# Output chain and feed-forward block of each batch placed inside the next batch's attention

### Which function is being tuned?

```python
# adapter, weights made for each batch b
dWd = ((h @ Wdd.T + bdd) * 0.1).reshape(B, 128, 256);  dWu likewise
x = x + relu(x @ (Wd + dWd).T + bd) @ (Wu + dWu).T + bu
# attention, 16 heads of 16
y = gamma_a * rmsnorm(x) + beta_a
q, k, v = split(y @ Wq.T), split(y @ Wk.T), split(y @ Wv.T)
x = x + alpha_a * (softmax(0.25 * q @ k.T) @ v -> rows) @ Wo.T
# feed-forward block, 1024 hidden columns
y = gamma_f * rmsnorm(x) + beta_f
x = x + alpha_f * ((silu(y @ gate_w.T) * (y @ hidden_w.T)) @ out_w.T + out_b)
```

### What does the change do?

Chain and block of batch b become stages at given score positions t (0 to 63) of batch b+1's attention; the last batch's run alone behind it. The scores alternate between two banks instead of three; gate and hidden product share bank 5 there, with single instead of double buffers for the activations, while the run alone keeps two of each. Maxima of a batch's first eight heads run in the previous batch's attention (positions 38 to 62), the rest in its own (from position 4). V is made and copied by halves of eight heads instead of by halves of rows. ScalarE takes two of the four bf16 casts of each q, k split that VectorE did. The hardware loops are written out.

```diff
-        FFN_BANK = (3, 7)
+        FFN_BANK = (2, 3)
+        SCORE_BANK = (4, 6)
...
+        def maxima_of(a, more):
+            if a == 0:
+                table = {t: [(0, e) for e in some] for t, some in spread(ORDER[NFIRST:NENT - 1], 0, 30).items()}
+            else:
+                table = {t: [(0, e) for e in some] for t, some in spread(ORDER[HALF + 1:NENT - 1], 4, 30).items()}
+                table[1] = [(0, ("turn", 1))]
+            table[31] = [(0, ("turn", 3))]
+            if more:
+                table.update({t: [(1, e) for e in some] for t, some in spread(ORDER[:HALF], 38, 63).items()})
+            return table
...
-        MID = ["bank_left", "uturn3", "outp0", "unorm3", "va0", "va1", "va2", "va3", "outp1", "vcopy0", "vcopy1", "xtwo", "before0",
-               "back_sum", "before1", "back_rows", "before2", "back_low", "gate0", "before3", "hid0", "before4"]
+        FFN = ["gate0", "hid0"]
         for f in range(1, FC):
-            MID += [f"gate{f}", f"before{2 * f + 3}", f"hid{f}", f"before{2 * f + 4}"]
-        MID += ["ffn_out", "step0", "result", "step1"]
+            FFN += [f"gate{f}", f"outc{f - 1}", f"hid{f}"]
+        FFN += [f"outc{FC - 1}"]
+        FRONT_AT = {9: ["xT"], 11: ["xcopy"], 13: ["xsplit"], 17: ["down"], 19: ["relu"], 22: ["up", "resid", "squares"],
+                    25: ["sum", "rroot"], 27: ["rows", "scale", "affine", "split"], 31: ["qk0", "qksplit0"],
+                    34: ["qk1", "qksplit1"]}
+        BACK_AT = {1: ["uturn3", "outp0", "unorm3"], 5: ["outp1"], 7: ["xtwo", "outp_left"], 11: ["back_sum"],
+                   13: ["back_rows"], 14: ["back_low"]}
...
+            if back:
+                first, last = (37, 62) if more else (18, 62)
+                for i, n in enumerate(FFN):
+                    put(first + (last - first) * i // len(FFN), "back", n)
+                put(62, "back", "ffn_out")
+                put(63, "back", "result")
...
+                def stacks(f, half):
+                    if f >= 1:
+                        sp.wait_ge(score_ready, 64 * f - 32 + 32 * half)
...
+                    for g in (1, 2, 3):
+                        turn(a, g)
+                    if more:
+                        parts(a + 1, 0)
+                        stacks(a + 1, 0)
+                        parts(a + 1, 1)
+                        if a < B - 2:
+                            load(a + 2)
+                        turn(a + 1, 0)
+                        stacks(a + 1, 1)
+                    if a >= 1:
+                        store_out(a - 1)
...
-                    if t >= 3:
-                        pe.wait_ge(exp_done, 64 * b + t - 2)
-                    pe.matmul(ps[:, 4 + t % 3, :], kst[0:KALL, 4 * g + j, kt * P:(kt + 1) * P], qst[0:KALL, 4 * g + j, :],
+                    if 64 * b + t >= 2:
+                        pe.wait_ge(exp_done, 64 * b + t - 1)
+                    pe.matmul(ps[:, SCORE_BANK[t % 2], :], kst[0:KALL, 4 * g + j, kt * P:(kt + 1) * P], qst[0:KALL, 4 * g + j, :],
...
+                def s_gate(b, more, f):
+                    if f == 0 and more:
+                        pe.wait_ge(v_copied, 2 * b + 5)
+                    if more is None:
+                        ffn_in(b, f, gw, 4, gate_ready, silu_done, f)
+                    else:
+                        ffn_in(b, f, gw, 5, gate_ready, act_ready, f)
+                def s_hid(b, more, f):
+                    if more is None:
+                        ffn_in(b, f, hw, 5, hid_ready, act_ready, f)
+                    else:
+                        ffn_in(b, f, hw, 5, hid_ready, silu_done, f + 1)
...
+                    for t in range(4 * STEPS):
+                        s, j = divmod(t, 4)
+                        score(a, s, j)
+                        for next_, entry in table.get(t, ()):
+                            maxima(a + next_, entry)
+                        if j == 1 and 16 * a + s >= 1:
+                            values(a - (s == 0), (s - 1) % STEPS)
+                        hook(stages.get(t, ()), front, own, back, a, more)
...
-                with pe.Fori(0, B - 1) as b:
-                    body(b, True)
-                body(B - 1, False)
+                for a in range(B):
+                    period(a)
+                values(B - 1, STEPS - 1)
+                alone(back, B - 1)
```

More of the change, by code:

```diff
@@ L112, in adapter_block_kernel @@
         rden = place("rden", [P, L // 32])
+        ut_at = end_of[0]
         ut = place("ut", [P, L // 32, 32])
@@ L288, in adapter_block_kernel @@
-        C38 = 3.0 / 8.0
[L293 to L299, removed]
@@ new lines, in adapter_block_kernel @@
+        SLOTS = [st % NPR for st in range(STEPS - 1)] + [1]
+        BEFORE_SLOT = [max(q for q in range(st - STEPS, st) if SLOTS[q] == SLOTS[st]) for st in range(STEPS)]
+        ORDER = []
+        for m in range(NT * NH):
+            ORDER.append(("unit", m))
+            if m == 17:
+                ORDER.append(("turn", 0))
+            elif m == 31:
+                ORDER.append(("turn", 1))
+            elif m == 49:
+                ORDER.append(("turn", 2))
+        ORDER.append(("turn", 3))
@@ new lines, in adapter_block_kernel, with spread @@
+        NENT = len(ORDER)
+        number = {e: i for i, e in enumerate(ORDER)}
+        HALF = number[("turn", 1)]
+        assert NENT == NT * NH + G and NENT % 2 == 0
+        NFIRST = number[("turn", 0)] + 4
+        BEFORE = [ORDER[2 * i:2 * i + 2] for i in range(4)] + [ORDER[8:NFIRST]]
+        def spread(found, first, last):
+            n = last - first
+            return {first + i: found[len(found) * i // n:len(found) * (i + 1) // n] for i in range(n)}
+        def maxima_of(a, more):
[8 more added lines that the diff above has]
+            return table
@@ new lines, in plan, with put @@
+        def plan(back, more):
+            table = {}
+            def put(t, kind, n):
+                table.setdefault(t, []).append((kind, n))
+            for t, names in BACK_AT.items():
+                for n in names if back else ():
+                    put(t, "back", n)
+            if back:
+                put(3, "own", "va1")
+                put(5, "own", "vcopy1")
+            put(8, "own", "moved")
+            for g in range(G - 1):
+                put(16 * g + 17, "own", f"uturn{g}")
+                put(16 * g + 19, "own", f"unorm{g}")
+            for t, names in FRONT_AT.items():
+                for n in names if more else ():
+                    put(t, "front", n)
+            if more:
+                if back:
+                    put(36, "back", "rows_left")
+                put(36, "front", "va0")
+                put(36, "front", "vcopy0")
+            if back:
+                first, last = (37, 62) if more else (18, 62)
[3 more added lines that the diff above has]
+                put(63, "back", "result")
+            return table
@@ L310, in adapter_block_kernel @@
[L310 to L313, removed]
+                 "qk0", "qksplit0", "qk1", "qksplit1", "va0", "va1", "vcopy0", "vcopy1", "late8", "late9", "late10"]
+        FRONT += ["before0", "late11", "before1", "late12", "before2", "late13", "before3", "late14", "before4"]
@@ L318, in run_stage, with hook, alone @@
                 table[name](*args, *([int(n[len(name):])] if n != name else []))
[L320 to L325, removed]
+        def hook(found, front, own, back, a, more):
+            for kind, n in found:
+                if kind == "front":
+                    run_stage(n, front, a + 1, False)
+                elif kind == "own":
+                    run_stage(n, own, a)
+                else:
+                    run_stage(n, back, a - 1, more)
+        def alone(back, b):
+            for n in ALONE:
+                run_stage(n, back, b, None)
         def first_front(front):
@@ L379, in stack @@
                                  qk_scr[w, heads].rearrange("h d s l -> (d s) h l")).then_inc(stack_loaded[half], 16)
[L381 to L390, removed]
-                        sp.sem_inc(passed_s, 1)
-                        stack(0, half)
-                        stack(1, half)
@@ L395, in turns @@
[L395 to L411, removed]
+                def stacks(f, half):
+                    if f >= 1:
+                        sp.wait_ge(score_ready, 64 * f - 32 + 32 * half)
+                        sp.sem_inc(passed_s, 1)
+                    sp.wait_ge(parts_stored[half], 96 * f + 96)
+                    sp.sem_inc(passed_s, 1)
+                    stack(0, half)
+                    stack(1, half)
@@ new lines, in parts, with turn, store_out @@
+                def parts(f, half):
+                    for w in range(2):
+                        sp.wait_ge(qk_b2, 4 * f + 2 * half + w + 1)
+                        store(w, half)
+                def turn(b, g):
+                    sp.wait_ge(neg_lo, G * b + g + 1)
+                    for part in range(2):
+                        row = KMAX + part
```

(144 more changed lines are left out.)

242 lines of the change are left out of this document (106 added, 136 removed).

### What does the profiler show before the change?

How to read it: one execution, slowest core, us unless ns; L and a number is a source line. 1 busy time by engine, 2 the same in 40 slices (tenths; PEclk the granted TensorE clock), 3 DMA queues, 4 the chain that set the end, 5 groups by cost and what they waited for, 6 DMA issues and landing times.

```text
span 601.2 us, 7926 instructions
## 1 busy us (share of the span) xinstructions
PE 517.0 (86%) x2535; PEld 284.7 (47%) x2535; DVE 358.6 (60%) x632; ACT 246.3 (41%) x438; POOL 122.3 (20%) x112
## 2 busy tenths in 40 slices
PE   6898668489989879989898899898979998986896
PEld 4565446211334457743245577333356762213684
DVE  1454444387676667777765677786756777723322
ACT  2455525212565331155752312557613117682311
POOL 0311442330121012232300122324001220000131
PEclk9999758655899979999999699999997999998799
DMA  9998333950013840010149200100591001000001
GB/s 292 368 391 300 108 128 114 239 120 2 1 46 115 220 95 1 2 36 1 53 138 233 48 1 0 35 1 1 165 232 21 1 0 37 2 1 0 1 0 35
DMA packets 43445, 53.80 MB, mean 89 GB/s; under 512 B 5856, under 2 KB 40416, under 8 KB 41504
## 3 DMA queue, kind: packets, MB, share of 16 engines
q1 hardware_dynamic: 42768, 52.61, 29.3%
q0 software_dynamic: 576, 0.79, 0.6%
q10 hardware_dynamic: 80, 0.13, 0.1%
HBM read 37.62 MB, written 15.73 MB: 89 GB/s over the span
## 4 chain that ended last, share of the span: by engine, by line
PE 55%; issue 18%; DVE 11%; DMA 8%; POOL 3%; ACT 3%; SPq 1%; DVEq 0%; POOLq 0%; ACTq 0%
PE ps L723 11%; PE ps L646 9%; PE ps L673 7%; DVE negmax L1036 5%; PE ps L728 5%; PE ps L705 4%; PE ps L663 4%; PE ps L501 3%; DMA dd_in<-in_L_cond_Wdd 2%; PE ps L709 2%; DMA dw_scr<-dw_out 2%; PE ps L512 1%; DMA kst<-qk_scr 1%; DMA dd_in<-in_L_cond_Wdu 1%; ACT probs L828 1%
## 5 line engine op out<-in xcount | busy, mean ns | idle before, releaser
L1036 DVE TENSOR_REDUCE negmax<-ps 128x1 f32<-128x512 f32 x256 | 163.5, 684 | 63.3 <-PE ps L646 61.9
L828 ACT ACTIVATE probs<-ps 128x512 f32<-128x512 f32 x256 | 137.4, 600 | 108.4 <-PE ps L663 107.9
L646 PE MATMUL ps<-kst,qst 96*128 96x512 bf16 x256 | 99.7, 422 | 20.2 <-DVE negmax L1036 9.7
L663 PE MATMUL ps<-qst,kst 98*128 98x512 bf16 x256 | 89.2, 394 | 5.0 <-ACT probs L828 4.9
L673 PE MATMUL ps<-probs,vaug 128*32 128x512 f32 x512 | 69.9, 619 | 6.0 <-ACT probs L828 4.3
L1241 POOL TENSOR_TENSOR acts<-act,acts 128x512 fp32r<-128x512 f32 x32 | 41.1, 1284 | 131.3 <-DVE acts L1115 131.3
L834 ACT ACTIVATE sg<-ps 128x512 f32<-128x512 f32 x32 | 19.1, 597 | 114.4 <-PE ps L728 114.4
L646 PEld LDWEIGHTS ps<-kst,qst 96*128 96x128 bf16 x256 | 22.6, 102 | 77.8 <-DVE negmax L1036 50.6
L663 PEld LDWEIGHTS ps<-qst,kst 98*128 98x128 bf16 x256 | 22.1, 99 | 75.5 <-ACT probs L828 60.0
L723 PE MATMUL ps<-ys,gw 128*128 128x512 f32 x128 | 42.6, 458 | 6.0 <-ACT ys L820 6.0
L501 PE MATMUL ps<-ident,dd_in 128*128 128x128 f32 x256 | 35.8, 298 | 8.8 <-DMA dd_in<-in_L_cond_Wdd 6.7
(11 more groups left out here) (150 smaller groups left out, 648.1 us busy)
## 6 DMA issues: line engine op xcount, KB each, us to landing
dd_in<-in_L_cond_Wdu SPq DMA_DIRECT2D x8, 1024.0 KB, 8.3
dd_in<-in_L_cond_Wdd SPq DMA_DIRECT2D x7, 1024.0 KB, 7.6
qst<-qk_scr SPq DMA_DIRECT2D x8, 768.0 KB, 6.1
kst<-qk_scr SPq DMA_DIRECT2D x8, 768.0 KB, 9.0
qk_scr<-qs SPq DMA_DIRECT2D x8, 384.0 KB, 4.8
qk_scr<-ks SPq DMA_DIRECT2D x8, 384.0 KB, 5.3
xnat<-in_x SPq DMA_DIRECT2D x4, 512.0 KB, 6.7
qk_scr<-qs SPq DMA_DIRECT2D x8, 256.0 KB, 5.0
```

The source lines that it names most:

```text
L646: pe.matmul(ps[:, bank, :], qst[0:KMAX, h, t * P:(t + 1) * P], kst[0:KMAX, h, :], start=True, stop=True).then_inc(max_ready, 1)
L663: pe.matmul(ps[:, 4 + t % 3, :], kst[0:KALL, 4 * g + j, kt * P:(kt + 1) * P], qst[0:KALL, 4 * g + j, :], start=True, stop=True).then_inc(s ...
L828: nc.scalar.activation(probs[:, s % NPR, j, :], ps[:, 4 + t % 3, :], ACT.Exp, scale=SCALE).then_inc(exp_done, 1)
L1036: nc.vector.tensor_reduce(negmax[:, h, t:t + 1], ps[:, bank, :], AX_X, ALU.max, negate=True).then_inc(max_read, 1)
```

### How fast was the old version?

| what | before |
|---|---|
| time, median of 3 runs | 600.35 us |
| the profiled execution: time / span | 603.03 us / 601.2 us |
| TensorE busy / granted clock, mean | 517.0 us (86%) / 0.914 |
| VectorE, ScalarE, GpSimd busy | 358.6, 246.3, 122.3 us |
| DMA moved | 53.80 MB |

### What did the forecast say?

The prediction took TensorE, working in program order, as the bound: 40 us of idle time and about 8 us of slow clock, less 3 x 7 us of new waits and about 17 us of coupling, leave 10 us: 590 us, range 564 to 616.

### What happened to the run time?

New time over old: 1.130, so slower.

The changed kernel takes 676.88 us (median of 4 runs, 675.13 to 679.24) against 599.43 us beside it: a ratio of 1.130, 95% interval 1.125 to 1.135. It is 77 us slower. The forecast was 590 us, with 616 us as the upper end. In three of the runs further down some of the four executions came out over 1.5% above the fastest; without these the medians of 646.87, 659.74 and 635.01 us would be 641.55, 658.01 and 632.56 us.

What follows compares the result with a forecast made beforehand.

Steps and rivals of the forecast that it cites:

- Idle time of 40 us is there to be won.: TensorE idle: 32 us in three loop periods, 5.3 us in the last attention; 40 us estimated with the first start.
- The stacks cost 5 us of wait in three periods, and 2 us more at the second half.: Before next-batch maxima: 18 us from product to maximum, about 12.5 us of TensorE work there; new waits 3 x 7 us.
- Mixing spares slow matmuls, some 8 us.: Output chain's granted clock 0.87 against 1.00 in the attention; mixing the stages may spare about 8 us of slow clock.
- ScalarE can carry the table loads.: Silu between exponentials: 1.28 us table load each way; ScalarE, busy some 50 us of 118, can carry it.
- The first half holds more VectorE than TensorE work, and 17 us go to their coupling in the first batch's attention.: First half of period: 64 maxima take 40.9 us of VectorE; about 17 us lost in first attention, without block to fill.
- The way in which it ends on the other side: 10 us more in each period, 620 us.: First half of each period: stack round trip and in-order waits cost 10 us more than counted, 590 + 30 = 620 us.

### Why was the prediction wrong?

The forecast was 590 us, faster by 10; the kernel takes 677 us. The main cause that the runs show is the stack round trip (the split parts of q and k go out to DRAM and come back as stacks), which the change moved onto TensorE's path: without the loads of stacks for later batches the changed kernel took 647 us, 30 of the 77 us. It isn't the whole. With the Silu replaced by an exponential as well, so that no tables are loaded for it, it took 635 us; two score banks in the place of three cost the kernel before 7.6 us. Of the 36 us that are left at 635 us, some 28 remain if the bank's price adds to the other two, and no run took them away.

The forecast is a sum, and the profiles have its parts. Waits for stacks: 21 us forecast, 22.4 us measured. All other idle time of TensorE: 40 us less and 17 us more forecast, 23 us less in all; measured 26.0 us more. Busy time: 8 us less by a better clock forecast; measured 25.2 us more.

- *Idle time of 40 us is there to be won.* This is the step that failed. TensorE's idle time was counted as a reserve that stages mixed together would fill. It grew by 48 us, from 84.2 to 132.6 us, and by 26 us apart from the waits for stacks. Before, the feed-forward block ran with 0.6 us idle in 44.8 us. In the changed kernel the part of a period in which chain and front share the attention has 14.9 us idle in 55.9 us, at a granted clock of 0.78. The likely reason: in one queue in program order, each stage of chain and front that isn't ready also stops the scores and maxima behind it, whose results the other engines then lack. That was argued from the traces and not tested alone.
- *The stacks cost 5 us of wait in three periods, and 2 us more at the second half.* This was right. The waits came to 22.9 us in all behind the first batch's own, against 21 us forecast, and from the first half's products to the first maximum 17.5 us passed in the second period, where 18 us were forecast. What was left out is the clock behind the waits: removing the loads gave 30 us, 10.5 us of it in the profile's busy time.
- *Mixing spares slow matmuls, some 8 us.* This failed too, and with the opposite sign. The granted clock fell from 0.914 to 0.877, and the same arithmetic kept TensorE busy 25 us longer. Filling the waits for stacks with 74 idle products made the kernel 8 us faster, 669 us.
- *ScalarE can carry the table loads.* It couldn't quite. In the last attention, where the block stands with no front, it was busy 65.8 of 105.2 us, and with an exponential in the place of the Silu, so that no tables are loaded for it, that period shrank to 97.0 us and the two before it by 0.2 and 5.3 us. The edit as a whole was worth 17 us, or 12 us on top of the one on the stacks; the forecast had nothing for it.
- *The first half holds more VectorE than TensorE work, and 17 us go to their coupling in the first batch's attention.* The forecast set all 64 maxima of a batch against the first half, where the change leaves 32, and gave no working for the 17 us. VectorE was busy 37.4 us of 61.2 us in the first half of the second period, TensorE 44.7 us, and with shorter maxima 13.7 us less VectorE work shortened the stretch by only 5.0 us: VectorE is not short of time there. In the first attention TensorE's waits for VectorE ahead of the maxima rose by 2.8 us (7.7 against 4.9); in each of the two middle periods, for which the forecast had nothing, by 8 us (9.7 and 9.5 against 1.5 and 1.6).
- *The way in which it ends on the other side: 10 us more in each period, 620 us.* This named the right place, the round trip and the waits in the first part of a period, with too small a size: the first attention grew by 22 us, the two periods behind it by 29 and 24 us.

What stays open is the rest. With neither later stacks nor tables for the Silu loaded it lies in the two middle periods (16.7 and 11.3 us), and by the traces chiefly in their first 31 positions, where chain and front now run side by side. The trace puts the idle time there down to VectorE ahead of the maxima, yet moving the maxima (674 us) or gathering the chain (671 us) took away 13 and 11 us of such waits and 3 and 6 us of the time, hardly more than the spread of the executions. That fits a path through the stages themselves, each handed on from engine to engine in program order, on which the maxima are only the place where the waiting shows. It was argued from these two misses, and no run took that path alone. Nor were other parts of the change tried alone: the loops written out, the halves of V, the casts moved to ScalarE, and the one bank and single buffers of the feed-forward block, behind which the trace shows 6.5 us of TensorE's waits (0.2 us before).

### What carries over to other kernels?

Idle time of an engine that works in program order need not be a reserve for a chain of dependent stages: give each stage's product enough independent work behind it before it is waited for, and measure that distance in microseconds of the trace (here 17.5 us from the q and k products to the first maximum on their stacks, with 10.1 us of TensorE work between). A wait of TensorE can cost more than its length: behind one of 4.69 us four products took 2.17 us instead of 1.19, while behind one of 1.27 us they ran at the full clock. Where most of a wait goes and the time stays, as when the maxima were moved (13 us of waits, 3 us of time), the releaser that the profile names need not be the cause.

### What did the runs show of the hardware?

In the timeline of the changed kernel two operations of VectorE that took 743 ns each in the kernel before took 3.12 us together beside one of GpSimd (L1170 was 737 to 2459 ns):

```profile
258.00 2.35 POOL L1289 TENSOR_TENSOR xs<-xr,xs 128x1024 fp32r<-128x1024 f32 x1 [4.95 <-DVE xs L1028]
...
258.44 3.12 DVE L1170 SCALAR_TENSOR_TENSOR ys<-yn,conds,ys 128x512 fp32r<-128x512 f32 x2
258.58 0.39 PE L716 MATMUL ps<-kst,qst 96*128 96x512 bf16 x1 [1.90 <-DVE negmax L1105]
...
262.22 0.61 PE L716 MATMUL ps<-kst,qst 96*128 96x512 bf16 x1 [2.95 <-DVE negmax L1105]
```

The longer of the two took 2.46 us and ends 0.55 us behind GpSimd's operation (258.44 + 2.46 against 258.00 + 2.35 us), and the next maximum on TensorE waits 2.95 us behind them; the wait of 1.90 us ended as they began. The same happens at 398 us. In the last period, with no front beside the chain, the two took 1.41 us. The Trainium skill, page "SBUF — State Buffer", section "SBUF: two separate sides", says that GpSimd and a VectorE operation with two inputs in SBUF share a pair of ports as an exclusive lock, on which the later one is blocked for the whole of the other's operation; this trace agrees, to within 0.2 us (0.55 us behind the lock where such an operation takes 0.74 us alone).

Table loads, in the last period of the changed kernel:

```profile
581.30 1.28 ACT L916 ACT_TABLE_LOAD   x1
582.60 0.60 ACT L916 ACTIVATE sg<-ps 128x512 f32<-128x512 f32 x1
583.22 1.28 ACT L910 ACT_TABLE_LOAD   x1
584.51 1.68 ACT L910 ACTIVATE probs<-ps 128x512 f32<-128x512 f32 x3
```

A load takes 1.28 us and the next function starts 0.01 to 0.02 us behind it. The Trainium skill, page "ScalarE: Activation LUTs", section "What ACT_TABLE_LOAD costs", adds a drain of about 1.38 us to each change of tables; these rows show the load and no drain.
